# The late mixing placed engine by engine, and the fourth shared group moved behind the experts

## Chip, cores and metric

One core of a Trainium2 chip. The metric is device microseconds of one execution, from outside; the profiled execution's span, from its first to its last instruction, is about 2 us shorter. Engines: PE (TensorE), DVE (VectorE), ACT (ScalarE), POOL (GpSimd), and SP, which here only issues DMAs.

## The reference, cut to what matters

x is 16 x 128 tokens of 256 channels. One decoder layer with three sublayers, each followed by a layernorm of the sum:

```python
x = layernorm(x + lightning_attention(x))          # 16 heads of 128, gate, rms norm, w_out
x = layernorm(x + wkv(w, u, k=x, v=ctx_2048))      # a scan over the 128 tokens of each sequence
x = layernorm(x + moe(x))
# moe: 8 experts, top 2, capacity 320 per expert and choice, hidden 1024, plus a rank-32 path
#   y = gelu(buf @ w1 + b1) @ w2 + b2 + gelu(buf @ wd) @ wu    for the slots of each expert
#   out = sum over the two choices of y[slot] * weight + 0.2 * (the same form, shared, on all tokens)
```

## The kernel before

Every float32 product is made of three float32r matmuls (lead x lead, lead x rest, rest x lead). So each weight and each activation is first split: a cast makes the lead, a subtraction makes the rest.

Tokens are worked in four groups (NG = 4) of 512. In stage 1 (attention, up to about 620 us) the mixing of group g-1, which is the wkv scan, its two layernorms and the router, is spread as 29 named steps (STEPS) over the head pairs of group g. The last group's mixing has no attention left to hide behind. It runs "late", between the units of stage 2.

Stage 2 is a list BLOCKS: shared groups 0 to 3, then experts 0 to 7. A block has 9 units: unit 0 is the rank-32 path, units 1 to 8 are slices of 128 hidden channels. All engines walk the same count n of units. PE does up(n) (L1054, six matmuls of 512 columns for a shared unit, twelve of 320 for an expert's), and three units later (LAG) down(n - 3) (L1061, L1076), which accumulates into y_ps. ACT does gelu(n) twice, into full and into the lead of hid. The rest of hid is a subtraction: on POOL for shared blocks (hidden_rest, L691), on DVE for experts (L1669). DVE evacuates a block (evac, L1652 for shared, L1654 for experts) at unit LAG - 1 of the next one. RING = 5 units of hid and four PSUM banks (up(k) waits for gelu(k - 4)) bound how far PE runs ahead.

Late mixing: one dict LATE gives each step a unit number, the same for all engines; each engine's mixing() does its part when its own count gets there. PE: ms, key0/key1, mix0/mix1, x2T0/x2T1, logits, places. ACT: copies and exponentials. DVE: everything between. POOL: the inverse roots, one multiplication (L680), and the scatters of routed rows to slot_rows in HBM. Those of group 2 are tied to steps 6 to 13 of the late mixing, those of group 3 go two per unit behind places (n = 28 to 31). At n = FIRST * 9 = 36 PE waits for expert 0's rows (load_rows, SP), turns them (turn_slots), does the three downs left over, and goes on. load_rows(e + 1) waits for meta(e) on DVE, which copies weights and targets out of rows_in; for expert 0 it stands at n = 37.

SETS numbers the weight sets: 0 for the shared blocks, 1 to 8 for the experts. While a set is used the next is loaded by SP and split: leads on ACT (w1) and DVE (w2), rests on POOL.

The end: the outputs of experts 0 to 6 go by indirect DMA (send, POOL) to expert_out, those of expert 7 to last_out. When expert 6 is sent, SP loads the two choices of all groups (parts), POOL adds them (add_parts, L821), DVE adds y_all (add_base, L1758). Behind expert 7: evac, five indirect sends, four loads of last_out, and per group combine (L1769 to L1776: add, statistics), POOL inverse root, ACT normalise (L1340), SP store.

Of the kernel before, what the change touches and what calls it, by code (L numbers as in the profile page):

```python
# [70 lines left out]
AT = {name: n for n, name in enumerate(STEPS)}  # L71
assert len(STEPS) <= PLACES * NP


def steps(first, last):

    return range(AT[first], AT[last] + 1)

# [26 lines left out]
def decoder_layer(nc, xT, x, ctxT, wp, wout, norm_w, slope, mix_w, mix_u, gate_w,  # L105
                  w1, b1, w2, wd, wu, out):
    ctx = ExitStack()
    with ctx:
# [47 lines left out]
        mixw_sb, mixu_sb = sb("mixw_sb", [P, CC]), sb("mixu_sb", [P, CC])  # L156
# [73 lines left out]
        with ExitStack() as scope:  # L230
# [39 lines left out]
            "w1_ld0 w1_ld1 wd_ld b1_ld w2_ld0 w2_ld1 wu_ld w1_lead w1_split wd_lead wd_split w2_lead w2_split x2_lead x2_split hid_rest hid_rest_e "  # L270
# [17 lines left out]
        BLOCKS = [("shared", g) for g in range(NG)] + [("expert", e) for e in range(E)]  # L288
# [27 lines left out]
        USE, RESTS, counts = [], [], {"low_rest": 0, "hid_rest": 0, "hid_rest_e": 0}  # L316
        for n in range(NB * UNITS):
            at, u = divmod(n, UNITS)
            USE.append(len(RESTS))
            for _ in columns(at):  # L320
                name = "low_rest" if u == 0 else ("hid_rest_e" if is_expert(at) else "hid_rest")
                counts[name] += 1
                RESTS.append((name, counts[name]))
# [4 lines left out]

        def quarter(t, q):
# [5 lines left out]
        assert set(LATE) == set(STEPS)  # L335
        if LATE["places"] >= FIRST * UNITS:
            LATE["choice"], LATE["places"] = FIRST * UNITS - 1, FIRST * UNITS - 1

        def late_steps(n):
            return [AT[name] for name in STEPS if LATE[name] == n]  # L340

# [19 lines left out]
        def _(sp):  # L361
# [182 lines left out]
            for h in range(2):  # L544
                load_w1(1, h)
            for h in range(2):
                load_w2(1, h)
            load_x2(2)
# [31 lines left out]
        def _(pool):  # L580
# [90 lines left out]
            def mixing(m, at, first_batch=False, late=False):  # L671

                if at == AT["ms"]:
                    inverse_root(ROOTS * m + 1, rms[:], rms_var[:])
                if at in (AT["stats1"], AT["mix1"]):
                    inverse_root(ROOTS * m + (2 if at == AT["stats1"] else 3), rstd[:, 0:GB], var_eps[:, 0:GB])
                if at == AT["quot3"]:
# [3 lines left out]
                n = at - AT["top"]  # L681
                if 0 <= n < K * GB and not first_batch:

                    if n == 0:
                        wait_apart(pool, s["rows_done"], ONE + m, waits)
                    scatter(*divmod(n, K))
# [48 lines left out]
            def group(g, first_batch, ahead=False):  # L735
                for hp in range(NP):
                    def step(place):
                        mixing(g - 1, PLACES * hp + place, first_batch)
# [12 lines left out]

            def hidden_rest(n):
                k = USE[n]
                rest(k + 1, "gelu_done", [h[:, 0:GT] for h in hid[n % RING]], full[k % 4][:], "hid_rest")
# [34 lines left out]

            for n in range(NB * UNITS):  # L790
# [12 lines left out]
                for step in late_steps(n):  # L803
                    mixing(NG - 1, step, late=True)
                sent = n - LATE["places"] - 1
                if LATE["places"] == FIRST * UNITS - 1:
                    if sent == -1:
                        wait_apart(pool, s["rows_done"], ONE + NG, waits)
                        for b in range(GB):
                            for k in range(K):  # L810
                                scatter(b, k)
                elif 0 <= sent < GB:
                    if sent == 0:
                        wait_apart(pool, s["rows_done"], ONE + NG, waits)
                    for k in range(K):
                        scatter(sent, k)
            def add_parts(g):

                pool.wait_ge(s[f"out_ld{g}"], 32)
                first, second = parts[g]  # L820
                g_.tensor_tensor(out=second, in0=first, in1=second, op=ALU.add).then_inc(s["parts_added"], 1)  # L821

            assert is_expert(NB - 1)
            for g in range(NG):
                add_parts(g)
            send(E - 1)
# [14 lines left out]
        def _(pe):  # L841
# [75 lines left out]
            def mixing(m, at, late=False):  # L917

                if at == AT["ms"]:
# [7 lines left out]
                for c, when in enumerate((AT["key0"], AT["key1"])):  # L927
                    if at == when:
# [8 lines left out]
                for c, when in enumerate((AT["mix0"], AT["mix1"])):  # L937
                    if at == when:
# [903 lines left out]
```

## Time and profile before

| what | value |
|---|---|
| runs | 1050.61 us median of 3 (1046.98 to 1051.28) |
| profiled execution | 1052.26 us, its span 1050.3 us |
| granted PE clock, mean | 0.972 |
| PE, DVE, ACT, POOL busy | 92%, 64%, 45%, 51% of the span |

How to read the views: times are from the span's start; a bracket at a row's end is the idle time of the engine ahead of it and what ended it; "x12" is a run of merged instructions; a granted clock of 1.0 is 2.4 GHz.

### The profile page before, as it was taken

The numbers are of one execution on the slowest core, as the hardware profiler recorded it, in microseconds if no ns is written. First come the engines' busy times: TensorE is split into PE (matmuls) and PEld (weight loads), VectorE is DVE, ScalarE is ACT, GpSimd is POOL, SyncE is SP. The second block draws the span as 40 slices with busy tenths as digits, with TensorE's granted clock in tenths as the row PEclk, the third lists the DMA queues.
The fourth block names the chain that finished last, engine by engine and source line by source line (L and its number), as shares of the span: only waits on it lengthen the run. The fifth ranks groups of instructions, "written<-read, shape, count | busy, mean of one in ns | idle before, by whom it ended". The sixth has DMA issues, their size and how long they took to land.

```text
span 1050.3 us, 18582 instructions
## 1 busy us (share of the span) xinstructions
PE 963.0 (92%) x6524; PEld 892.4 (85%) x6528; DVE 676.2 (64%) x1175; ACT 474.5 (45%) x881; POOL 536.8 (51%) x445
## 2 busy tenths in 40 slices
PE   5799999999999999999989997989699999999960
PEld 4699998988998988998878987878699999999960
DVE  3755545679666688666898667954346655556564
ACT  4454543352333342333433343735356666566523
POOL 5675754444323473322764346966525544555453
PEclk9999999999999999999999999999889999999995
DMA  7657567675454553456544531520234333233054
GB/s 254 208 170 266 184 240 235 198 221 172 134 168 162 185 156 119 163 181 204 182 136 143 187 112 53 190 100 31 69 112 126 100 124 107 92 135 108 18 171 167
DMA packets 90510, 159.67 MB, mean 152 GB/s; under 512 B 9246, under 2 KB 41282, under 8 KB 90434
## 3 DMA queue, kind: packets, MB, share of 16 engines
q1 hardware_dynamic: 83842, 138.58, 40.1%
q0 software_dynamic: 6592, 20.08, 5.4%
q8 instruction: 48, 0.79, 0.3%
q14 instruction: 28, 0.23, 0.1%
HBM read 113.91 MB, written 45.76 MB: 152 GB/s over the span
## 4 chain that ended last, share of the span: by engine, by line
PE 73%; DVE 15%; issue 4%; DMA 3%; ACT 2%; POOL 1%; SPq 1%; DVEq 0%; ACTq 0%; POOLq 0%
PE proj_ps L853 19%; PE y_ps L1061 10%; PE val_ps L865 8%; PE y_ps L900 7%; PE proj_ps L1054 7%; PE mixed_ps L887 5%; PE score_ps L877 4%; PE score_ps L1054 3%; PE mixed_ps L1054 3%; PE val_ps L1061 2%; PE turn_ps L914 2%; DVE pre L1406 1%; DVE gated L1371 1%; DVE den L1442 1%; ACT square L1151 1%
## 5 line engine op out<-in xcount | busy, mean ns | idle before, releaser
L853 PE MATMUL proj_ps<-x,w_both 128*128 128x512 f32 x1152 | 295.8, 401 | 10.1 <-DVE x L1556 8.4
L853 PEld LDWEIGHTS proj_ps<-x,w_both 128*128 128x128 f32 x1152 | 209.4, 191 | 48.6 <-DVE x L1556 8.4
L710 POOL TENSOR_TENSOR sq_sum<-sq_sum,square 128x512 f32<-128x512 f32 x64 | 82.7, 1293 | 262.6 <-ACT square L1151 262.0
L691 POOL TENSOR_TENSOR w_p<-w_stage,w_p 128x512 fp32r<-128x512 f32 x72 | 102.9, 1441 | 114.1 <-ACT w_p L1179 79.1
L1061 PE MATMUL y_ps<-w_p,hid 128*128 128x256 f32 x1152 | 153.6, 285 | 2.9 <-DVE hid L1669 1.8
L1061 PEld LDWEIGHTS y_ps<-w_p,hid 128*128 128x128 f32 x1152 | 149.0, 194 | 5.8 <-issue 3.6
L1669 DVE TENSOR_TENSOR hid<-full,hid 128x320 fp32r<-128x320 f32 x128 | 83.8, 666 | 92.1 <-ACT hid L1302 91.7
L1145 ACT ACTIVATE tanh_qk<-proj_ps 128x512 f32<-128x512 f32 x128 | 75.9, 596 | 107.7 <-PE proj_ps L853 107.7
L865 PE MATMUL val_ps<-w_both,x 128*128 128x256 f32 x768 | 104.3, 285 | 6.8 <-DVE v_sb L1353 6.8
L900 PE MATMUL y_ps<-wo_both,gated 128*128 128x256 f32 (+1 forms) x768 | 106.0, 288 | 3.7 <-POOL gated L713 3.7
L900 PEld LDWEIGHTS y_ps<-wo_both,gated 128*128 128x128 f32 x768 | 98.1, 190 | 9.0 <-POOL gated L713 5.0
L865 PEld LDWEIGHTS val_ps<-w_both,x 128*128 128x128 f32 x768 | 96.6, 191 | 8.3 <-DVE v_sb L1353 8.2
L713 POOL TENSOR_TENSOR gated<-gated_full,gated 128x512 fp32r<-128x512 f32 x64 | 97.1, 1517 | 8.4 <-DVE gated L1371 5.1
L1145 ACT ACTIVATE tanh_v<-val_ps 128x512 f32<-128x512 f32 x64 | 38.3, 598 | 134.6 <-PE val_ps L865 134.6
L1054 PE MATMUL proj_ps<-feed,w_p 128*128 128x320 f32 (+1 forms) x480 | 88.5, 331 | 0.0
L1353 DVE SCALAR_TENSOR_TENSOR v_sb<-tanh_v,val_ps 128x512 f32<-128x512 f32 x64 | 43.5, 680 | 67.0 <-ACT tanh_v L1145 66.6
L887 PEld LDWEIGHTS mixed_ps<-masked,v_sb 128*128 128x128 f32 x512 | 65.8, 191 | 18.2 <-DVE masked L1358 11.8
L1054 PEld LDWEIGHTS proj_ps<-feed,w_p 128*128 128x128 f32 x480 | 75.1, 191 | 3.2
L887 PE MATMUL mixed_ps<-masked,v_sb 128*128 128x128 f32 x512 | 68.8, 277 | 8.7 <-DVE masked L1358 6.3
L1353 DVE SCALAR_TENSOR_TENSOR q_sb<-tanh_qk,proj_ps 128x512 f32<-128x512 f32 x64 | 43.8, 684 | 43.2 <-ACT tanh_qk L1145 42.7
L1145 ACT ACTIVATE tanh_g<-proj_ps 128x512 f32<-128x512 f32 x64 | 38.2, 597 | 71.7 <-PE proj_ps L853 71.7
L877 PE MATMUL score_ps<-q_sb,k_sb 128*128 128x128 f32 x512 | 67.7, 275 | 0.2
(245 smaller groups left out, 1601.5 us busy)
## 6 DMA issues: line engine op xcount, KB each, us to landing
w_both<-w_parts SPq DMA_DIRECT2D x72, 512.0 KB, 4.4
w_stage<-in_w SPq DMA_DIRECT2D x36, 512.0 KB, 4.3
w_parts<-w_both SPq DMA_DIRECT2D x24, 512.0 KB, 4.9
w_both<-w_parts SPq DMA_DIRECT2D x48, 256.0 KB, 3.3
wo_both<-wo_parts SPq DMA_DIRECT2D x24, 512.0 KB, 5.2
w_stage<-in_wp SPq DMA_DIRECT2D x24, 256.0 KB, 4.8
slot_rows<-init_row POOLq DMA_DIRECT2D x8, 650.0 KB, 5.0
rows_in<-slot_rows SPq DMA_DIRECT2D x8, 650.0 KB, 4.2
```

The source lines that it names most:

```text
L691: g_.tensor_tensor(out=parts_[1], in0=whole, in1=parts_[0].bitcast(F32), op=ALU.subtract).then_inc(s[done], 1)
L713: g_.tensor_tensor(out=gated[r][1][:], in0=gated_full[:], in1=gated[r][0][:].bitcast(F32), op=ALU.subtract)\
L853: m = nc.tensor.matmul(proj_ps[bank][:], w_slot[i][:, a:a + HD], x_parts[g][k][:, c, :], start=(n == 0), stop=(n == len(products) - 1))
L865: m = nc.tensor.matmul(val_ps[:, b, :], x_parts[g][k][:, c, t:t + T], w_slot[i][:, a:a + 2 * HD], start=(n == 0), stop=(n == len(products) ...
L877: m = nc.tensor.matmul(score_ps[:, t], k_sb[r][:, t], q_sb[r][:, t], start=True, stop=True)
L887: m = nc.tensor.matmul(mixed_ps[:, t], v_sb[:, b, r * HD:(r + 1) * HD], masked[r][:, t], start=True, stop=True)
L900: m = nc.tensor.matmul(y_ps[:, b, :], gated[r][i][:, b * T:(b + 1) * T], w, start=False, stop=(last and i == 1), skip_group_check=True)
L1054: m = nc.tensor.matmul(to, lhs, feed[at % 2][k][:, c, cols], start=(j == 0), stop=(j == len(products) - 1))
L1061: m = nc.tensor.matmul(accs[j], hid[n % RING][i][:, j * P:(j + 1) * P], w2_p[k][:, f * C:(f + 1) * C], start=False, stop=(f == FC - 1 and ...
L1145: nc.scalar.activation(to, of, ACT.Tanh, scale=0.5).then_inc(s[done], 1)
L1353: v.scalar_tensor_tensor(out=to, in0=r, scalar=1.0, in1=ps, op0=ALU.add, op1=ALU.mult).then_inc(s[done], 1)
L1669: v.tensor_tensor(rest, full[k % 4][:, 0:cols.stop - cols.start], lead.bitcast(F32), ALU.subtract) .then_inc(s["hid_rest_e"], 1)
```

## The change

- Block order: shared 0, 1, 2, experts 0 to 7, shared 3. The shared weights are therefore a tenth set, loaded and split again behind expert 7's.
- hidden_rest of shared blocks moves from POOL to DVE.
- LATE becomes a dict per engine, with DVE's steps earlier in places; places goes from n = 27 to 26, choice from 26 to 25. Evacuation of a shared block moves to the head of unit 1.
- In late mixing the arguments of the second pair of exponentials are made by ACT (four Relu with bias) instead of DVE, and all four exponentials stand together at n = 9; the multiplication on POOL becomes four quarters on DVE.
- x2 leads of shared groups 1 and 2 move from DVE to ACT (L1624); load_x2(2) goes ahead of load_w2(1).
- POOL sends the eight scatters of group 2 at n = 5 and the eight of group 3 at n = 26, each in one go. meta(0) moves right behind the split of expert 0's slots. Expert 1's slots are turned at units 3, 5, 7 instead of 2, 4, 6.
- The end: add_parts, add_base and combine of groups 0 and 1 move into the last block; only groups 2 and 3 are combined behind the loop.

```diff
-        BLOCKS = [("shared", g) for g in range(NG)] + [("expert", e) for e in range(E)]
+        BLOCKS = [("shared", g) for g in range(NG - 1)] + [("expert", e) for e in range(E)] + [("shared", NG - 1)]
...
-        LATE = dict(ms=2, sum1=2, stats1=4, x1=4, key0=6, key1=6, top=6, diff=7, keep_arg=8, exp_args=9, keep_arg_d=10,
-                    exp_args_d=10, new_terms=11, num=12, den=13, den_kept=14, num_kept=15, num_new=16, quot1=17, quot2=18,
-                    quot3=19, mix0=21, mix1=21, x2=22, x2T0=24, x2T1=24, logits=25, choice=26, places=27)
+        LATE = dict(
+            PE=dict(ms=2, key0=6, key1=6, mix0=21, mix1=21, x2T0=24, x2T1=24, logits=25, places=26),
+            ACT=dict(key0=6, key1=6, keep_arg_d=7, new_terms=9, x2T0=24, x2T1=24, logits=25),
+            DVE=dict(ms=2, sum1=2, stats1=3, x1=4, top=6, diff=6, keep_arg=7, exp_args=7, new_terms=9, den=10, den_kept=11,
+                     num_kept=11, num_new=12, quot1=15, quot2=17, quot3=19, mix0=21, mix1=21, x2=22,
+                     logits=25, choice=25, places=26),
+            POOL=dict(ms=2, stats1=3, mix1=21))
...
+            SCATTERS, PLACED = 5, 26
             for n in range(NB * UNITS):
                 at, u = divmod(n, UNITS)
-                if u and not is_expert(at):
-                    hidden_rest(n)
...
                 rests_of_weights(at, u)
+                if at == NB - 1 and u in (1, 2):
+                    add_parts(2 * u - 2)
+                    add_parts(2 * u - 1)
                 if u == 3 and at and is_expert(at - 1):
                     send(BLOCKS[at - 1][1])
+                mixing(NG - 1, late_steps("POOL", n))
+                if n in (SCATTERS, PLACED):
+                    wait_apart(pool, s["rows_done"], ONE + NG - (n == SCATTERS), waits)
+                    for b in range(GB):
+                        for k in range(K):
+                            scatter(b, k)
...
+                if late and "keep_arg_d" in now:
+                    act.wait_ge(s["diff_done"], 1)
+                    for c in range(CC):
+                        half_ = slice(c * GT, (c + 1) * GT)
+                        nc.scalar.activation(keep_d[:, half_], diff[:, half_], ACT.Relu, bias=mixu_sb[:, c:c + 1])
+                        nc.scalar.activation(new_d[:, half_], diff[:, half_], ACT.Relu, scale=-1.0, bias=neg_mixu[:, c:c + 1])\
+                          .then_inc(s["clamped"], 1)
...
+            for n in range(NB * UNITS):
+                at, u = divmod(n, UNITS)
+                if n == FIRST * UNITS:
+                    for turn in range(TURNS):
+                        split_slots(0, turn)
+                    meta(0)
+                if u == 1 and at and not is_expert(at - 1):
+                    evac(at - 1)
+                if n == 10:
+                    mixing(NG - 1, ["num"], late=True)
+                if u == 0:
+                    low_rest(n)
+                else:
+                    hidden_rest(n)
+                if u == LAG - 1 and at and is_expert(at - 1):
+                    evac(at - 1)
...
+                for step in late_steps("DVE", n):
+                    mixing(NG - 1, [step], late=True)
+                    if step == "ms":
+                        split_x2(1)
+                if n == 13:
+                    split_x2(2)
+                if at == NB - 2 and u == 4:
+                    split_x2(NG - 1)
+                if at == NB - 1 and 3 <= u < 3 + NG - 1:
+                    add_base(u - 3)
+                if at == NB - 1 and u >= UNITS - 2:
+                    combine(u - UNITS + 2)
+
+            combine(NG - 2)
+            evac(NB - 1)
+            dve.wait_ge(s["down_evac"], TILES[NB])
+            add_base(NG - 1)
+            combine(NG - 1)
```

## Rows read from the trace of the kernel before

**Rows 1.** The page's part 1: busy time, share of the span, instructions.
```profile
PE 963.0 (92%) x6524; PEld 892.4 (85%) x6528; DVE 676.2 (64%) x1175; ACT 474.5 (45%) x881; POOL 536.8 (51%) x445
```

**Rows 2.** Waits of PE, 600 to 780 us: total, times, longest, in us.
```profile
PE turn_ps L914 <- DMA rows_in<-slot_rows: 10.2, 2, 7.2
PE y_ps L1076 <- DVE y_all L1652: 5.1, 2, 3.3
```

**Rows 3.** PE in order of time (start us, us), 640 to 1018 us.
```profile
644.63 2.44 PE L1054 MATMUL mixed_ps<-feed,w_p 128*128 128x512 f32 x6
...
693.85 0.80 PE L914 MATMUL turn_ps<-ident,mix 128*128 128x128 f32 x4 [0.62 <-POOL mix L680]
...
728.64 1.59 PE L1061 MATMUL y_ps<-w_p,hid 128*128 128x256 f32 x12
...
731.46 1.59 PE L1061 MATMUL y_ps<-w_p,hid 128*128 128x256 f32 x12
...
743.02 1.08 PE L914 MATMUL turn_ps<-ident,rows_in 128*128 128x128 f32 x4 [3.01 <-DMA rows_in<-slot_rows]
...
751.07 1.92 PE L1054 MATMUL proj_ps<-feed,wd_p 128*128 128x320 f32 x12
...
946.99 1.92 PE L1054 MATMUL proj_ps<-feed,wd_p 128*128 128x320 f32 x12
...
978.89 1.04 PE L1054 MATMUL score_ps<-feed,wd_p 128*128 128x320 f32 x6
...
1009.94 5.99 PE L1061 MATMUL y_ps<-w_p,hid 128*128 128x256 f32 x48 [1.84 <-DVE hid L1669]
```

**Rows 4.** Busy time of each engine between the key copies and the mix.
```profile
645.60:693.70 48.10, 42.48 (x253) 37.48 (x251) 43.66 (x34) 27.77 (x38) 38.94 (x32) 0.96 0.46 162
```

**Rows 5.** Groups of DVE in that stretch: busy us, mean ns, idle before.
```profile
L1456 DVE RECIPROCAL keep_e<-keep_e 128x256 f32<-128x256 f32 x4 | 6.8, 1732 | 0.0
...
L1652 DVE SCALAR_TENSOR_TENSOR y_all<-y_ps,y_all 128x256 f32<-128x256 f32 x8 | 2.8, 404 | 0.0
L1433 DVE TENSOR_SCALAR new_d<-top 128x1024 f32<-128x1024 f32 x1 | 2.6, 2603 | 0.0
...
L1421 DVE TENSOR_TENSOR keep_e<-diff,step_w 128x1024 f32<-128x1024 f32 x1 | 2.2, 2192 | 0.0
```

**Rows 6.** ACT in order of time, around the first exponential.
```profile
656.84 1.28 ACT L1166 ACT_TABLE_LOAD   x1
658.13 1.06 ACT L1166 ACTIVATE keep_e<-keep_e 128x1024 f32<-128x1024 f32 x1
```

**Rows 7.** DVE in order of time: end of places, meta(0), combines.
```profile
718.90 0.16 DVE L1517 COPY row<-best 128x8 f32<-128x8 f32 x1
...
756.50 1.23 DVE L1717 COPY target_f<-rows_in 128x2 f32<-128x2 f32 x1
...
1030.63 1.23 DVE L1769 TENSOR_TENSOR ctx_sb<-step_w,ctx_sb 128x1024 f32<-128x1024 f32 x1 [9.92 <-DMA step_w<-last_out]
...
1040.21 1.23 DVE L1769 TENSOR_TENSOR new_d<-new_e,new_d 128x1024 f32<-128x1024 f32 x1
```

**Rows 8.** POOL in order of time: scatters, the last send of expert 6, add_parts.
```profile
721.42 1.07 POOL L667 DMA_INDIRECT slot_rows<-row,slot_at  x1 [0.17 <-issue]
...
735.93 0.97 POOL L667 DMA_INDIRECT slot_rows<-row,slot_at  x1 [0.30 <-ACT hid L1302]
...
995.83 0.97 POOL L765 DMA_INDIRECT expert_out<-x,target  x1 [0.30 <-issue]
...
1003.64 2.41 POOL L821 TENSOR_TENSOR ctx_sb<-step_w,ctx_sb 128x1024 f32<-128x1024 f32 x1 [5.52 <-DMA ctx_sb<-expert_out]
```

**Rows 9.** SP's DMA issues in order of time (start us, issue us).
```profile
738.69 0.39 SPq L539 DMA_DIRECT2D rows_in<-slot_rows  x1
...
759.54 0.39 SPq L539 DMA_DIRECT2D rows_in<-slot_rows  x1
...
1026.64 0.36 SPq L573 DMA_DIRECT2D step_w<-last_out  x1
```

More of the change, by code:

```diff
@@ L70, with steps_at @@
          "num_kept num_new quot1 quot2 quot3 mix0 mix1 x2 x2T0 x2T1 logits choice places").split()
[L71 to L77, printed above, removed]
+PLACE = {name: n for n, name in enumerate(STEPS)}
+assert max(PLACE.values()) < PLACES * NP
+def steps_at(place):
+    return [name for name in STEPS if PLACE[name] == place]
 def wait_apart(eng, sem, value, waits):
@@ L1028, in _ @@
                 for hp in range(NP):
[L1029 removed]
+                    pair(g, hp, hp == NP - 1, lambda place: mixing(g - 1, steps_at(PLACES * hp + place)), first=(hp == 0))
             banks = [proj_ps[0], proj_ps[1], score_ps, mixed_ps]
@@ L1114, in _ @@
             outs(NG * NP - 1, 1, True)
-            for step in late_steps(2):
-                mixing(NG - 1, step, late=True)
+            mixing(NG - 1, late_steps("PE", 2), late=True)
             pe.wait_ge(s["gated_done"], ONE + 2 * NP * NG)
@@ L1135, in _ @@
                     downs += 1
-                if is_expert(at + 1) and at + 1 > FIRST and u in (2, 4, 6):
-                    turn_slots(BLOCKS[at + 1][1], u // 2 - 1)
-                for step in late_steps(n):
-                    mixing(NG - 1, step, late=True)
+                if turns_at(at, u) is not None:
+                    turn_slots(*turns_at(at, u))
+                mixing(NG - 1, late_steps("PE", n), late=True)
         @block.scalar
@@ L1328, in _ @@
                     y_out(NG - 1)
+                if n in LEAD_AT:
+                    lead_x2(LEAD_AT[n])
                 leads_of_weights(at, u)
-                if is_expert(at + 1) and at + 1 > FIRST and u in (2, 4, 6):
-                    copy_slots(BLOCKS[at + 1][1], u // 2 - 1)
-                for step in late_steps(n):
-                    mixing(NG - 1, step, late=True)
+                if turns_at(at, u) is not None:
+                    copy_slots(*turns_at(at, u))
+                mixing(NG - 1, late_steps("ACT", n), late=True)
             for g in range(NG):
@@ L1602, in group @@
                 for hp in range(NP):
-                    pair(g, hp, lambda place: mixing(g - 1, PLACES * hp + place), ends=last and hp == NP - 1)
+                    pair(g, hp, lambda place: mixing(g - 1, steps_at(PLACES * hp + place)), ends=last and hp == NP - 1)
                     if last and hp == 2:
@@ L1758, in add_base, with combine @@
                 v.tensor_tensor(second, second, y_all[:, g * GB:(g + 1) * GB, :], ALU.add).then_inc(s["base_added"], 1)
-            for g in range(NG - 1):
-                add_base(g)
-            evac(NB - 1)
-            add_base(NG - 1)
-            for g in range(NG):
+            def combine(g):
                 first, second = parts[g]
@@ L1809, in sets @@
         own = [lay(f["L0_ffn_s" + name])]
-        return own + [lay(f["L0_ffn_" + name][e]) for e in range(E)]
+        return own + [lay(f["L0_ffn_" + name][e]) for e in range(E)] + own
     def thrice(w):
```

232 lines of the change are left out of this document (104 added, 128 removed).

## The prediction, on record before the changed kernel was run

> **What bounds the kernel now.** I read the page's busy shares first: PE is busy for 963 of 1050.3 us [rows 1], and no other engine comes near. So only three things can move the time: PE work, PE idle time, and what lies outside PE's work. The change leaves PE's count of matmuls alone, so I went for the gaps. Between 600 and 780 us PE waits twice for the rows of an expert (10.2 us, the longer 7.2) and twice for an evacuation of a shared block (5.1 us) [rows 2]. The PE rows show the price behind a gap: six 512-column matmuls take 2.44 us at 644.63, right behind a wait, where a whole unit of up and down takes 731.46 - 728.64 = 2.82 us at full clock, so about 1.4 each [rows 3]. That is 1.2 GHz against 2.4, for about 4 us each time, or some 2 us lost. The 7 blocks from 751.07 to 978.89 take 227.8 us; a later one takes 978.89 - 946.99 = 31.9 us, so the first took 227.8 - 6 x 31.9 = 36.4 us [rows 3]. Behind PE's last matmul, about 1017.4 us (1009.94 with 48 matmuls in 5.8 us, then twelve more at 0.12), come 33 us in which PE does nothing: evacuation, five sends, the load of last_out, four combines, the stores.
>
> So the change attacks two places: the drain at the end, and the stretch between the attention and the first expert. In the second the shared block that was moved had also covered the latency of the router.
>
> **Step 1, the late mixing up to the mix turn.** Between the key copies and the end of the mix multiplication lie 48.1 us, of which DVE is busy 43.66 [rows 4]: here DVE sets the pace and not PE. What goes: the arguments of the second exponentials, four instructions with one at 2603 ns among them [rows 5], 4.5 us together; the lead of x2, 1.7. What comes: in units 7 to 19 eleven rests of 128x512. One of 128x1024 with two SBUF inputs takes 1.23 us alone [rows 7] and 2.19 beside POOL [rows 5], so the half costs 0.6 to 1.1 alone or disturbed, and POOL's own price of about 1.5 is the upper bound; I take 0.7, as POOL will be quiet: 7.7 us. Four multiplications of 128x256 add 0.4 each, 1.6. What becomes cheaper: eight DVE operations of this stretch ran beside a POOL subtraction, 0.9 to 2.3 us over their quiet price, like the 2192 ns of L1421 against 1.23 [rows 5, 7]. POOL's rests were what disturbed them; about 8 us. Sum: 43.7 - 6.2 + 7.7 + 1.6 - 8.1 = 38.7 us of DVE work. To that come waits that the new order has: all four exponentials stand behind gelu(9) and one table load, so the first pair is there 1.28 + 2.1 us after it, some 5 us after DVE gave its arguments [rows 6]; and evac(0) and evac(1), now at the head of unit 1, wait for PE's last down, 3.5 us together. Sum 47 us, one less than 48.1. With the clock losses behind two new small PE gaps (down(12), down(13) wait for their rest behind the mixing steps, 2 us each) I give the mix turn a gain of 1.5 us, between -1 and +4, key copies 1 us earlier included: 692.3 instead of 693.85 [rows 3]. The 5.1 us of evacuation waits go [rows 2], but PE then waits for DVE instead, so this is no gain of its own.
>
> ACT pays four Relu of 0.6 us, two leads of 1.0 and saves two table loads of 1.28 [rows 6]: 2 us more work, beside slack. By the trace the exponential starts 1.29 us after the start of its table load [rows 6]. The Trainium skill (ScalarE: Activation LUTs, What ACT_TABLE_LOAD costs) says that a switch costs a drain of 1.38 us more, 2.66 in all, which would make the two saved loads worth 5.3 us instead of 2.6; the rows don't show such a drain, and I go by the rows.
>
> **Step 2, router to expert 0's rows.** Before, routing ended at 718.90 + 0.16 = 719.1 [rows 7]. In the changed kernel 1.5 us come from step 1; the split of x2 for group 3, 1.9 us between logits and choice, is gone; a disturbed operation in choice gives 1.0; a rest and a weight lead, 1.2, are now ahead. That gives 719.1 - 1.5 - 1.9 - 1.0 + 1.2 = 715.9. Now eight scatters run at once: 0.97 + 0.30 = 1.28 us each [rows 8], so the last starts at 715.9 + 0.2 + 7 x 1.28 = 725.1. From the last scatter's start to the load it took 738.69 - 735.93 = 2.8 us, from the load's issue to the turn 743.02 - 738.69 = 4.3 us [rows 3, 8, 9]. The turn comes at 732.2, against 743.02. PE has nothing left between: it stands from about 713 to 732, 19 us, with downs 24 to 26 queued behind the turn. Then, as before, 751.07 - 743.02 = 8.05 us of turns and three downs at the lower clock, and the first expert unit starts at 740.2 instead of 751.07: 10.9 us gained (7 to 14). So of the 9 x 2.82 = 25.4 us of work that leave this place, PE loses more than half in the new wait.
>
> **Step 3, expert 1's rows.** The load at 759.54 comes right behind meta(0), which starts at 756.50 [rows 7, 9], and PE's 7.2 us wait is for it [rows 2]. Now meta(0) stands right behind the split of the slots, at about -2 us from the first unit; the load goes at +1, lands at +5, and the first turn is at unit 3, +8. The wait and its slow clock go. A first block without it takes 31.9 less three downs of 1.8, 26.5, and up to 1 us of gelu: 27.3 instead of 36.4, 9.1 gained (0 if the load is held by something else, then 36).
>
> Sum of steps 2 and 3: 20.0 us. Experts 1 to 7 keep their 31.9; the last needs no slots turned, 1.0 less. So the shared block now last starts at T = 978.89 - 20.0 + 31.9 - 1.0 = 989.8 us.
>
> **Step 4, the last block and the end.** Without waits its ups end at T + 24.2 (9 x 1.4, expert 7's last three downs 5.4, five shared downs 6.2), and the last four downs take 5.8. POOL has in this block: a w2 rest at T + 0.4, add_parts 0 and 1 (2.41 each [rows 8]) to 6.5, a w1 and a w2 rest to 9.7 (held by ACT and DVE leads of unit 1), add_parts 2 and 3 to 14.5, then send(7): the last of five starts at 14.7 + 4 x 1.28 = 19.9. With 2.5 us of landing SP can load last_out at T + 22.4, and the first is usable 1030.63 - 1026.64 = 4.0 later, T + 26.4 [rows 7, 9]. But combine(0) stands at unit 7 on DVE, ahead of hidden_rest of unit 8, and waits for it. A combine takes (1040.21 - 1030.63) / 3 = 3.2 us [rows 7]; so that rest ends at T + 30.4, and PE, finished with its ups at 24.2, stands 6 us and begins its last 5.8 us at the low clock: T + 38. Before, this wait was 1.84 us [rows 3]. Then the second half of the evacuation (two of 404 ns [rows 5]), add_base 1.23, and from the start of the last combine to the end 1050.3 - 1040.21 = 10.1 us [rows 7]: T + 50.2. Combines 1 and 2 (6.4 us) lie beside the last downs. The second load and split of the shared weights (four w1, four w2 rests on POOL, the leads, 2.2 MB) goes where every expert's did, and in rows POOL is half idle there; rest_w2's last quarter stands behind the sends at T + 22, and PE asks for it at 24: hidden, with 2 us to spare.
>
> 989.8 + 50.2 = 1040.0 us of span, against 1050.3. The profiled execution was 1052.26 for that span, 2 more, and the median of the runs is 1.65 below the profiled one: 1040.4. I say 1040, 1.0% faster.
>
> **Rivals.** *The ending is not held (15%).* If the sends go 2.5 us earlier (POOL's rests of unit 1 in time, add_parts overlapped), combine(0) finds its data at unit 7, PE goes on at T + 26.6 at full clock, and the end is some 6 us earlier: 1034. For it: only 2 us are missing. Against: the POOL queue is full by its own rows.
>
> *Expert 1's rows still hold PE (8%).* If the load is late for another reason (SP stands behind load_wd(2) to load_w1(2), or DVE reaches meta late), 9.1 us stay: 1049, no change by the bound below.
>
> *The drain is longer (10%).* Scatters beside a full write queue; landing took 2.8 us, and a us on each of scatter start, landing and load gives 5 more: 1046.
>
> *DVE becomes the bound (9%), slower.* Place: the late mixing, n = 3 to 26. If the rests cost DVE 1.57 us, POOL's bound, instead of 0.7 (11 x 0.87 = 9.6 us in the stretch) and its other operations stay as slow as now (8.1), the mix turn comes 17.7 us later than in my sum, and everything behind it: 1058. It decides from 12 us on, as there my gain is used up. For it: DVE is already busy 43.66 of 48.1 us [rows 4]. Against: what disturbs DVE are POOL's subtractions, and the change removes 24 of them. By the Trainium skill (SBUF — State Buffer, Who interferes with whom) an operation with two SBUF inputs on DVE is blocked by a GpSimd one that reads SBUF, and by the order of issue; 1.23 against 2.19 us agrees [rows 5, 7]. Under that rule every moved rest could be held by whatever POOL still does there, which is this rival.
>
> **The numbers.** Forecast 58%, the rivals 15, 8, 10 and 9%. The range 1030 to 1050 takes in the forecast (its own bounds: step 1 and 2 give -3 to +4, step 4 -6 to +3), the unheld ending and the two mild rivals, and leaves the slower one out. Faster means under 1045.4, slower over 1055.9 (0.5%, what a measurement of this kernel can tell): the forecast and the unheld ending, and some of the drain, give 0.78 faster; 0.14 within; 0.08 slower.
>
> **What would show it.** A PE wait for rows_in of about 19 us near 713; no second such wait; expert blocks of 31.9 us as before; the tensor wait for a hid rest of some 5 us right ahead of the last 48 matmuls, with a VectorE wait for last_out in front of it; 12 to 13 us from PE's last matmul to the end. DVE rests of 128x512 at 0.7 us. I am wrong in direction if the mix turn comes after 704 us, or the rests take over 1.3 us.

## The result, and the profile after

The changed kernel takes **1042.23 us** (median of 13 runs, 1038.74 to 1045.21) against 1048.76 for the kernel before (13 runs, 1046.35 to 1051.35, the first three among them): ratio 0.9935, 95% interval 0.9921 to 0.9948. That is 6.5 us faster, where I forecast 1040 and 10.6 us. Some 1.9 us of the difference are the baseline: my forecast stood on the first three runs, 1050.61, and against 1048.76 it would have read 0.8%.

The profiled execution took 1043.79 us, its span 1042.0, the mean granted clock 0.976. Part 1 of its page (busy time, share, instructions), to be read against [rows 1]:

```profile
PE 961.3 (92%) x6528; PEld 890.3 (85%) x6528; DVE 687.7 (66%) x1212; ACT 477.8 (46%) x890; POOL 504.4 (48%) x421
```

PE's work is the same. DVE has 11.5 us more, POOL 32.4 less. PE's waits, first from 600 to 780 us, where [rows 2] showed two waits for rows and two for an evacuation:

```profile
PE turn_ps L913 <- DMA rows_in<-slot_rows: 19.9, 1, 19.9
PE y_ps L1060 <- DVE hid L1693: 3.8, 3, 2.1
PE turn_ps L913 <- DVE x L1400: 2.3, 1, 2.3
PE turn_ps L913 <- DVE mix L1478: 1.8, 1, 1.8
PE mixed_ps L1053 <- POOL w_p L703: 1.5, 1, 1.5
```

PE in order of time, the rows that answer to [rows 3]:

```profile
641.82 0.63 PE L913 MATMUL turn_ps<-ident,x 128*128 128x128 f32 x4 [2.25 <-DVE x L1400]
...
692.94 0.63 PE L913 MATMUL turn_ps<-ident,mix 128*128 128x128 f32 x4 [1.80 <-DVE mix L1478]
...
731.96 1.09 PE L913 MATMUL turn_ps<-ident,rows_in 128*128 128x128 f32 x4 [19.86 <-DMA rows_in<-slot_rows]
...
739.55 1.04 PE L1053 MATMUL mixed_ps<-feed,wd_p 128*128 128x320 f32 x6
...
766.06 1.04 PE L1053 MATMUL proj_ps<-feed,wd_p 128*128 128x320 f32 x6
...
988.28 1.53 PE L1053 MATMUL mixed_ps<-feed,wd_p 128*128 128x512 f32 x6
...
1020.95 8.56 PE L1060 MATMUL y_ps<-w_p,hid 128*128 128x256 f32 x48 [7.82 <-DVE hid L1693]
```

Read it as stations: mix turn, rows turn, first expert unit, second expert block, start of the last block (T in the prediction, 988.28), last downs. The last block from all sides, POOL first, then SP, then DVE:

```profile
998.83 2.38 POOL L802 TENSOR_TENSOR keep_e<-diff,keep_e 128x1024 f32<-128x1024 f32 x1
1001.16 2.86 POOL L802 TENSOR_TENSOR new_d<-new_e,new_d 128x1024 f32<-128x1024 f32 x1
1004.17 1.00 POOL L773 DMA_INDIRECT last_out<-x,target  x1 [0.15 <-issue]
1005.47 1.41 POOL L773 DMA_INDIRECT last_out<-x,target  x1 [0.30 <-issue]
...
1010.68 0.98 POOL L773 DMA_INDIRECT last_out<-mix,target  x1 [0.30 <-issue]
```

```profile
1012.93 0.36 SPq L583 DMA_DIRECT2D step_w<-last_out  x1
```

```profile
1016.93 1.23 DVE L1757 TENSOR_TENSOR ctx_sb<-step_w,ctx_sb 128x1024 f32<-128x1024 f32 x1 [3.38 <-DMA step_w<-last_out]
...
1020.12 0.68 DVE L1693 TENSOR_TENSOR hid<-full,hid 128x512 fp32r<-128x512 f32 x1
...
1031.60 1.22 DVE L1757 TENSOR_TENSOR new_d<-new_e,new_d 128x1024 f32<-128x1024 f32 x1
```

The chain is plain: two add_parts, five sends, the load, combine(0) waiting on DVE for it, and behind combine(0) the last hidden rest that PE stands for.

Where the 8.3 us of span between the two profiled executions lie (before 751.07, 36.4 for the first block, 1050.3 [rows 3]): up to the first expert unit 11.5 less, in the first expert block 9.9 less, from the second block to the end 13.1 more. In the first of these a loss of 1.8 is contained that is no part of the change: the first late unit started at 622.66 against 620.87, with a lower granted clock in the first 100 us.

### The profile page after: what moved, and what is told of

It is laid out like the page before. It is cut to its first block, busy times and chain, and to the rows that moved or that the text cites. A ratio compares the mean times of both kernels' runs of the same rounds, so it can differ in the third digit from the quotient of the medians.

```text
span 1042.0 us, 18600 instructions
## 1 busy us (share of the span) xinstructions
PE 961.3 (92%) x6528; PEld 890.3 (85%) x6528; DVE 687.7 (66%) x1212; ACT 477.8 (46%) x890; POOL 504.4 (48%) x421
## 4 chain that ended last, share of the span: by engine, by line
PE 75%; DVE 12%; issue 5%; POOL 3%; ACT 2%; DMA 2%; SPq 0%; DVEq 0%; POOLq 0%; ACTq 0%
PE proj_ps L852 19%; PE y_ps L1060 12%; PE val_ps L864 8%; PE y_ps L899 7%; PE proj_ps L1053 7%; PE mixed_ps L886 5%; PE score_ps L876 4%; PE mixed_ps L1053 4%; PE score_ps L1053 3%; PE val_ps L1060 2%; PE turn_ps L913 2%; POOL slot_rows L677 1%; DVE gated L1384 1%; DVE pre L1419 1%; DVE den L1459 1%
## 5 line engine op out<-in xcount | busy, mean ns | idle before, releaser
L852 PE MATMUL proj_ps<-x,w_both 128*128 128x512 f32 x1152 | 296.1, 401 | 10.9 <-DVE x L1578 9.0
L703 POOL TENSOR_TENSOR w_p<-w_stage,w_p 128x512 fp32r<-128x512 f32 x80 | 114.2, 1438 | 124.2 <-ACT w_p L1187 77.2
L1693 DVE TENSOR_TENSOR hid<-full,hid 128x320 fp32r<-128x320 f32 (+1 forms) x160 | 110.6, 703 | 90.9 <-ACT hid L1314 90.1
L1060 PE MATMUL y_ps<-w_p,hid 128*128 128x256 f32 x1152 | 156.5, 289 | 11.7 <-DVE hid L1693 11.7
L1060 PEld LDWEIGHTS y_ps<-w_p,hid 128*128 128x128 f32 x1152 | 151.1, 197 | 15.2 <-issue 10.8
L1053 PE MATMUL proj_ps<-feed,w_p 128*128 128x320 f32 (+1 forms) x480 | 91.9, 329 | 0.0
```

The lines of the kernel that those rows point to most:

```text
L703: g_.tensor_tensor(out=parts_[1], in0=whole, in1=parts_[0].bitcast(F32), op=ALU.subtract).then_inc(s[done], 1)
L852: m = nc.tensor.matmul(proj_ps[bank][:], w_slot[i][:, a:a + HD], x_parts[g][k][:, c, :], start=(n == 0), stop=(n == len(products) - 1))
L1053: m = nc.tensor.matmul(to, lhs, feed[at % 2][k][:, c, cols], start=(j == 0), stop=(j == len(products) - 1))
L1060: m = nc.tensor.matmul(accs[j], hid[n % RING][i][:, j * P:(j + 1) * P], w2_p[k][:, f * C:(f + 1) * C], start=False, stop=(f == FC - 1 and ...
L1693: v.tensor_tensor(rest, full[k % 4][:, 0:cols.stop - cols.start], lead.bitcast(F32), ALU.subtract) .then_inc(s["hid_rest"], 1)
```

## The experiments

In "block back" kernels shared block 3 stands ahead of the experts again. "To first unit" is the time from the first late unit to the first expert unit, which leaves out what the attention did in that run. Each ratio is to the runs of the kernel before that were made beside it (their medians lay between 1048.30 and 1048.76), so it is not the quotient of two medians of the table.

| kernel | us, median | ratio to before, interval | to first unit | first expert block |
|---|---|---|---|---|
| before | 1048.76 | | 130.2 | 36.4 |
| before, meta(0) early | 1043.92 | 0.9948 [0.9929, 0.9967] | 127.3 | 30.6 |
| the same, evacuation early | 1042.57 | 0.9953 [0.9935, 0.9971] | 131.8 | 26.5 |
| **after** | 1042.23 | 0.9935 [0.9921, 0.9948] | 116.9 | 26.5 |
| after, meta(0) late | 1049.47 | 1.0009 [0.9994, 1.0024] | 116.9 | 34.2 |
| after, rests on POOL | 1049.83 | 1.0011 [0.9998, 1.0024] | 126.4 | 26.5 |
| after, combines late | 1040.04 | 0.9912 [0.9896, 0.9928] | | |
| after, sends first | 1038.89 | 0.9907 [0.9891, 0.9924] | | |
| after, both | 1038.16 | 0.9893 [0.9874, 0.9912] | | |
| after, block back | 1031.06 | 0.9825 [0.9804, 0.9845] | 117.4 | 26.5 |
| block back, rests on POOL | 1043.01 | 0.9942 [0.9924, 0.9961] | 130.5 | 26.5 |
| block back, spread | 1029.48 | 0.9818 [0.9801, 0.9834] | | |
| block back, spread, repaired | **1025.68** | 0.9776 [0.9756, 0.9796] | 114.0 | 26.5 |

### The place of meta(0)

```diff
                     for turn in range(TURNS):
                         split_slots(0, turn)
-                    meta(0)
...
+                if n == FIRST * UNITS + 1:
+                    meta(0)
                 for step in late_steps("DVE", n):
```

This one is the changed kernel with the old place:

> The changed kernel with meta(0) back at the end of unit 1 of expert 0. Theory A: the first expert block goes from 26.5 to 33 to 36 us and the gain over the kernel before falls from 6.5 us to between -3 and 0: 1049 to 1052, ratio 1.000 to 1.003. Theory B: no more than 2 us slower than the changed kernel, ratio under 0.996.

Measured: 1049.47, 7.2 us over the changed kernel; all of its gain gone. The second wait for rows is back, 5.50 us at 751.08, and the first block is 34.2 us instead of 26.5. Step 3 is shown.

The early place alone, in the kernel before:

> The kernel before with one edit: meta(0) directly behind the split of expert 0's slots. Theory A (the two profiles: first expert block 36.4 us before, 26.5 after; everything early 13.3 us earlier, the end 13.2 us longer): nearly the whole gain of the change is this one placement, so the kernel before with it alone gains 9 us (7 to 10), ratio 0.991, and its PE wait of 7.2 us for rows_in is gone. Theory B (the gain is the ending that was moved beside the last block; this wait is only replaced by the next one, such as gelu or the weights of set 1): within 2 us of before, the first block still over 33 us.

Measured: 4.6 us under the 1048.47 of the kernel before beside it, half of what I expected. The 7.2 us wait went, but the block was 30.6 us, for what had been hidden behind it came out (PE, that run). The 127.3 us to the first unit in the table flatters this kernel: the rows turned 121.9 us behind the first late unit, as in the kernel before (122.2), and only what follows, up to the first unit, took 5.4 us at the full granted clock where it had taken 8.05 [rows 3].

```profile
755.83 1.17 PE L1076 MATMUL y_ps<-wu_sb,low_sb 98*128 98x256 f32 x4 [2.25 <-DVE y_all L1652]
```

So in the change this gain needs its neighbour, the evacuation at the head of unit 1. Next, both in the kernel before:

```diff
+                if u == 1 and at and not is_expert(at - 1):
+                    evac(at - 1)
                 if u == 0:
                     low_rest(n)
...
-                if at and u == LAG - 1:
+                if u == LAG - 1 and at and is_expert(at - 1):
                     evac(at - 1)
```

> The kernel before with meta(0) directly behind the split of expert 0's slots (as in the run before, 1043.9) and the evacuation of a shared block at the head of unit 1 instead of behind the rest of unit 2. Theory A (in the run with meta alone the first expert block was still 30.6 us, since the evacuation of shared block 3 was the next thing to be late, 2.25 us plus clock): both waits gone, the first block takes 26.5 us, some 4 us less than with meta alone, 1040. Rival B: the evacuation ahead of the rest of unit 1 makes that rest late, and the wait only changes its name: 1043 to 1044.

Measured: the block is 26.5 us as theory A had it, and the time is unchanged all the same (the two intervals lie over each other). The 4 us came back ahead of it, 3.0 before the rows turn (124.9 us behind the first late unit) and 1.5 behind it, where the clock was low again. PE's waits from 600 to 800 us in that run:

```profile
PE turn_ps L914 <- DVE x L1387: 5.3, 1, 5.3
PE y_ps L1061 <- POOL hid L691: 4.4, 4, 2.8
PE turn_ps L914 <- POOL mix L680: 3.5, 1, 3.5
```

In the run with meta(0) alone the mix wait was 0.3 and those for POOL's rests 2.6. An evacuation that stands early makes DVE wait for PE's last down (2.1 us at the first of them), and the late mixing queues behind it. Why the changed kernel, which has the same early evacuation, loses less by it was not tested.

### The rests on DVE

```diff
-                name = "hid_rest" if u else "low_rest"
+                name = "low_rest" if u == 0 else ("hid_rest_e" if at >= FIRST else "hid_rest")
...
+                if u and at < FIRST:
+                    k = USE[n]
+                    rest(k + 1, "gelu_done", [h[:, 0:GT] for h in hid[n % RING]], full[k % 4][:], "hid_rest")
                 if n % 2 and n < 2 * QUARTERS:
                     rest_w2(0, n // 2)
...
                 if u == 0:
                     low_rest(n)
-                else:
+                elif at >= FIRST:
                     hidden_rest(n)
```

> The changed kernel with the rests of hid of shared blocks 0 to 2 back on GpSimd; shared block 3 keeps them on VectorE. Theory A (GpSimd's subtractions slow VectorE's two-input operations, 2.19 us instead of 1.23, about as much as the rests cost it): the mix turn comes 0 to 4 us later than 692.9, the time within -1 and +4 us of the changed kernel. Theory C (VectorE is overfull with the rests, 24 of 0.69 us = 16.6 us): the mix turn comes 4 us or more earlier and the kernel is 3 us or more faster than the changed one.

Measured: 1049.83, 7.6 us slower than the changed kernel, more than any theory had. The cause that theory A names is there, and so are others. DVE's groups between 640 and 700 us in this run (busy, mean ns, idle before):

```profile
L1689 DVE TENSOR_TENSOR low_sb<-full,low_sb 32x512 fp32r<-32x512 f32 x2 | 6.3, 3140 | 2.1 <-ACT full L1311 2.1
L1462 DVE TENSOR_TENSOR_SCAN den<-keep_e,new_e 128x1024 f32<-128x1024 f32 x1 | 3.3, 3322 | 0.0
...
L1468 DVE TENSOR_TENSOR mix<-top,num 128x1024 f32<-128x1024 f32 x1 | 2.2, 2199 | 0.0
```

and in the changed kernel, between 645 and 693 us:

```profile
L1693 DVE TENSOR_TENSOR hid<-full,hid 128x512 fp32r<-128x512 f32 x12 | 8.1, 684 | 1.5 <-ACT hid L1314 1.3 <-DVE diff L1435 0.2
...
L1686 DVE TENSOR_TENSOR low_sb<-full,low_sb 32x512 fp32r<-32x512 f32 x2 | 3.2, 1590 | 0.4 <-ACT full L1308 0.4
...
L1459 DVE TENSOR_TENSOR_SCAN den<-keep_e,new_e 128x1024 f32<-128x1024 f32 x1 | 2.3, 2286 | 0.0
...
L1465 DVE TENSOR_TENSOR mix<-top,num 128x1024 f32<-128x1024 f32 x1 | 1.2, 1226 | 0.0
```

The same multiplication costs 1.23 us alone and 2.20 beside POOL's subtractions. The Trainium skill (SBUF — State Buffer, Who interferes with whom) has a VectorE operation with two SBUF inputs blocked while GpSimd reads SBUF; these two rows agree. Another cause is order on POOL: its rests stood behind eight scatters sent in one go, and PE waited for them. PE in that run:

```profile
642.61 1.08 PE L916 MATMUL turn_ps<-ident,x 128*128 128x128 f32 x4 [5.14 <-DVE x L1403]
...
655.21 2.59 PE L1063 MATMUL y_ps<-w_p,hid 128*128 128x256 f32 x12 [3.20 <-POOL hid L703]
...
684.02 2.90 PE L1056 MATMUL score_ps<-feed,wd_p 128*128 128x512 f32 x6 [4.02 <-issue]
```

The first row is the key turn, whose wait is 2.25 us in the changed kernel. The last is up(18), which stood until x2 of group 2 was split on the slower DVE at 682.71. How much of the 7.6 us each of these takes was not separated.

### Where the shared block stands

Shared block 3 back ahead of the experts, nine weight sets as before, the tail in the order of the kernel before, all else as changed:

```diff
-        BLOCKS = [("shared", g) for g in range(NG - 1)] + [("expert", e) for e in range(E)] + [("shared", NG - 1)]
+        BLOCKS = [("shared", g) for g in range(NG)] + [("expert", e) for e in range(E)]
...
+                if n == 25:
+                    split_x2(NG - 1)
```

> The changed kernel with the shared block 3 back ahead of the experts (nine weight sets, add_parts, add_base and combine behind the loop as before; its x2 split at unit 25); the late mixing, the rests on VectorE and the early meta(0) stay. Theory A: the router's latency (PE waits 19.9 us in the changed kernel) goes under the shared block again, first expert unit at about 743 instead of 739.6, and the end behind expert 7 is 13 us shorter: 1033 (1030 to 1036), ratio 0.985, so the moved block itself costs 9 us. Theory B (moving the block is where the gain comes from): 1045 or slower, ratio over 0.996.

Measured: **1031.06, 11 us faster than the changed kernel**. The headline part of the change is a loss, the rest of it gains more than the whole. PE in this run has no wait for rows:

```profile
732.00 0.60 PE L914 MATMUL turn_ps<-ident,rows_in 128*128 128x128 f32 x4
...
737.39 1.92 PE L1054 MATMUL proj_ps<-feed,wd_p 128*128 128x320 f32 x12
...
983.43 1.04 PE L1054 MATMUL mixed_ps<-feed,w_p 128*128 128x320 f32 x6
986.27 5.99 PE L1061 MATMUL y_ps<-w_p,hid 128*128 128x256 f32 x48 [1.79 <-DVE hid L1694]
```

and SP issued the load of the rows at

```profile
723.85 0.39 SPq L549 DMA_DIRECT2D rows_in<-slot_rows  x1
```

With the 4.3 us from load to turn [rows 3, 9] the rows could have been turned at 728.2, and PE came at 732.00. So with the block in place the router has 3.9 us to spare. Without it PE would come 25.4 us earlier, at 706.6, and stand until 728.2: 21.6 of the 25.4 us are cover. What the trade leaves is in the table: 117.4 us to the first expert unit with 27 + 9 shared units, 116.9 with 27. At the end the drain behind the last expert up is 1026.7 - 984.3 = 42.4 us (983.43 and 0.88 for its matmuls), in the changed kernel 53.7 from T. The 25.4 us of shared work that moved there hid 14.1 us of drain and lengthened the end by 11.3. The edit moves the block, its second weight set and the order of the end together; the last block's experiments below show how much the order has in it.

To see whether the cover also saves the rests' place:

> The changed kernel with shared block 3 ahead of the experts (1031.1) and the rests of the shared blocks back on GpSimd. Theory A (what the rests on GpSimd disturb on VectorE lengthens the late mixing, as in the run with shared block 3 last, where it cost 7.6 us, all of it seen again at expert 0's rows): with the shared block in front of the experts the router has 25 us of cover, so a router that is some 6 us late no longer shows, and only the PE waits for the rests and for the mix turn cost: 1034 to 1037. Rival B (the late mixing's PE waits are the whole price): the full 7.6 us, 1038.5. Rival C (VectorE is relieved of 24 rests and PE gains): 1031 or less.

Its edit is the one shown for the rests. Measured: 1043.01, 12 us slower than with the rests on DVE. All theories missed, B least. The rows did come in time, but cover for the router is none for PE's own waits:

```profile
PE y_ps L1064 <- POOL hid L703: 6.3, 2, 3.5
PE turn_ps L917 <- DVE x L1404: 5.1, 1, 5.1
PE score_ps L1057 <- issue: 4.0, 1, 4.0
```

PE's waits from 623 to 780 us sum to 17.2 us, in the run with the rests on DVE to 8.4, and the mean granted clock there is 0.95 against 0.99. The longest of a rest, 3.45 us at 734.49, is a rest behind the second eight scatters.

### The last block

Step 4 had missed, so its two suspects were moved, one at a time and then both.

```diff
-                if at == NB - 1 and u >= UNITS - 2:
-                    combine(u - UNITS + 2)
...
-            combine(NG - 2)
+            for g in range(NG - 1):
+                combine(g)
             evac(NB - 1)
```

> The changed kernel with the combines of groups 0 and 1 taken out of units 7 and 8 of the last block; groups 0 to 2 are combined on VectorE behind the last hidden rest and ahead of the last evacuation. Theory A (combine(0), waiting for last_out ahead of hidden_rest of unit 8, holds PE's last 48 downs: 7.82 us of wait, and 8.56 instead of some 5.8 us for the downs themselves at the lower clock): the 7.8 us wait goes, the downs start some 26.6 us behind the start of the block instead of 32.7 and take 6 us. VectorE then has three combines of 3.2 us from the landing of last_out on (28.7), evacuates at 38.3 and starts the last combine at about 40 instead of 43.3: 3 us shorter, 1039. Rival B (VectorE's own row of combines sets the end, wherever they stand): the PE wait goes, the time doesn't move, 1042 within 1 us. Rival C: slower by the 1.5 us of the add_base and evacuation that now come late, 1044.

```diff
-                if at == NB - 1 and u in (1, 2):
-                    add_parts(2 * u - 2)
-                    add_parts(2 * u - 1)
+                if at == NB - 1 and u == 1:
+                    add_parts(0)
+                    add_parts(1)
                 if u == 3 and at and is_expert(at - 1):
                     send(BLOCKS[at - 1][1])
+                if at == NB - 1 and u == 4:
+                    add_parts(2)
+                    add_parts(3)
...
-                if at == NB - 1 and 3 <= u < 3 + NG - 1:
+                if at == NB - 1 and 3 <= u < 3 + NG - 2:
                     add_base(u - 3)
...
+            add_base(NG - 2)
             combine(NG - 2)
```

> The changed kernel with GpSimd's order in the last block turned round: send(7) right behind the rests of unit 2, the parts of groups 2 and 3 added in unit 4 instead of 2, and add_base(2) behind the loop. Theory A (the landing of last_out is late because two add_parts of 2.4 us and their waits stand ahead of the five sends): the first send goes some 10.5 us behind the block's start instead of 15.9, last_out is there 5 us earlier, at 23.7, combine(0) holds the last downs by 3 us or less instead of 7.8, and the kernel gains 4 to 5 us: 1037.5. Rival B (what makes the sends late is the evacuation of expert 7, or the load stays late behind other DMAs): first send within 1 us of where it was, time the same, 1042. Rival C: the parts that are now added late, and the w2 rest behind them, hold PE's last downs instead: 1042 or more, with a wait for w_p or base.

Both edits together:

> The changed kernel with both repairs of its last block: send(7) ahead of the parts of groups 2 and 3 (alone 1038.9), and no combine in units 7 and 8 (alone 1040.0). Theory A (the last block has two limits in a row, the landing of last_out and the order in front of PE's last downs): the last downs start without a hold, last_out is there some 5 us before the combines, and the last combine starts some 2 us earlier than with the sends alone: 1036.5. Rival B (VectorE's row of combines, evacuation and add_base sets the end): 1038.9 as with the sends alone. In either case it stays over the 1031 of the version with the shared block in front: what remains is the time that the block takes where it is not needed as cover.

| from the start of the last block, us | after | combines late | sends first | both |
|---|---|---|---|---|
| first send | 15.9 | 15.9 | 10.7 | 10.8 |
| load of last_out | 24.7 | 24.6 | 18.9 | 18.9 |
| PE's wait ahead of the last downs | 7.82 | 2.17 | 4.45 | 2.17 |
| last downs start | 32.7 | 27.0 | 29.3 | 27.0 |
| the 48 downs | 8.56 | 7.49 | 8.49 | 7.47 |
| end | 53.7 | 51.4 | 50.4 | 50.7 |
| median, us | 1042.23 | 1040.04 | 1038.89 | 1038.16 |

Combines late: nearest to theory A, with 2.2 us in the medians where 3 were expected (the two intervals overlap a little; the end in the table came 2.3 us earlier). Sends first: theory A in kind; the load came 5.8 us earlier, more than I had thought, and the kernel gained 3.3, less; combine(0) started at 1013.13, still ahead of the last rest. Both together: rival B. PE's hold is gone and last_out is early, yet the end lies 50.7 us behind the block's start, as with the sends alone; the 0.7 us between the medians are inside the spread of the runs. The row of four combines, the evacuation and add_base(3) on DVE sets the end there. The tail order is thus worth 3 to 4 us, and the best of these kernels stays 7 us above the one with the block in front.

### Toward a better kernel

With the block in front, PE's late-mixing waits have nothing to hide in, so I spread DVE's steps:

```diff
-                     num_kept=11, num_new=12, quot1=15, quot2=17, quot3=19, mix0=21, mix1=21, x2=22,
+                     num_kept=12, num_new=13, quot1=15, quot2=17, quot3=18, mix0=21, mix1=21, x2=22,
...
-                if n == 13:
+                if n == 16:
                     split_x2(2)
```

> The changed kernel with shared block 3 back ahead of the experts (1031.1 in its run), and VectorE's late mixing spread more evenly: num_kept at n = 12 instead of 11, num_new and the first quotient at 13 instead of 12, the last quotient at 18 instead of 19, the split of x2 for group 2 at 16 instead of 13. There the PE had waits of 0.48, 1.27 and 2.10 us for hidden rests and 1.80 for the mix turn, with cover for none of them. Theory A (PE is the bound in this stretch, so each wait is worth its time and some clock): the waits of 1.27, 2.10 and 1.80 go, 5 us and up to 1 of clock: 1025.5. Rival B: VectorE is full there, so the waits move by two units and stay: 1030 to 1032.

Measured: 1029.48, neither. The mix wait and one of the rests went, but two others came, one my own doing:

```profile
651.93 1.65 PE L1054 MATMUL mixed_ps<-feed,w_p 128*128 128x512 f32 x6 [1.45 <-POOL w_p L703]
...
677.62 2.00 PE L1054 MATMUL score_ps<-feed,wd_p 128*128 128x512 f32 x6 [2.75 <-issue]
```

PE runs three units ahead, so x2 that unit 18 wants has to be split by about n = 15. Repaired, with the first scatters behind the w2 rests:

```diff
-            SCATTERS, PLACED = 5, 26
+            SCATTERS, PLACED = 9, 26
...
-                if n == 16:
+                if n == 14:
                     split_x2(2)
```

> The spread version of the run before (1029.5) with the split of x2 for group 2 at n = 14 instead of 16, and the eight scatters of group 2 at n = 9 instead of 5. In that run PE waited 2.75 us for the split (up(18) had no x2) and 1.45 us for a w2 rest that stood behind the scatters on GpSimd. Theory A (both are PE idle time in a stretch where PE is the bound): both go, with their clock, and the time falls by about 5 us to 1024.5. Rival B: VectorE is so full that the hidden rest behind the split is late instead (2 us): 1027. Rival C: the scatters at n = 9 delay the write of row for x2 and with it the router: more than 1029.

Measured: 1025.68 (1025.51 to 1025.85), close to theory A: 23.0 us under the 1048.65 of the kernel before beside it, and 16.6 us under the changed one. Its mix turn comes without a wait:

```profile
685.85 0.60 PE L914 MATMUL turn_ps<-ident,mix 128*128 128x128 f32 x4
...
734.44 1.91 PE L1054 MATMUL proj_ps<-feed,wd_p 128*128 128x320 f32 x12
```

## Why the prediction came out as it did

**The direction was right. The size was 2.2 us off in the medians (1040 forecast, 1042.23 measured) and 2.0 in the span, and that it was so close is in part luck: I had T 1.5 us too late and what follows 3.5 us too short, and the attention's 1.8 us in this execution had already made the first of these smaller.**

*Step 1.* Mix turn at 692.94, forecast 692.3. With the 1.8 us of the attention taken off, it came 2.7 us earlier than before, not 1.5. But the gain lies elsewhere than I had it. The key turn waited 2.25 us, where the kernel before has

```profile
643.04 1.09 PE L914 MATMUL turn_ps<-ident,x 128*128 128x128 f32 x4 [5.26 <-DVE x L1387]
```

That is 3 us, of which I had taken 1, and it comes from the moved rests: with them on POOL the wait is 5.14. The stretch behind it, from DVE's first scan to its last mix multiplication, did not become shorter:

```profile
643.59:692.80 49.21, 40.41 (x45) 0.97 0.46 158
```

DVE is busy 40.4 us there for my 38.7 (43.66 before [rows 4]), the rests at 684 ns for my 0.7 us; its waits for PE's last downs ahead of the two evacuations were 5.5 us for my 3.5. So 49.2 us stand against 48.1 before, where my sum had 47. Not in my sum was the 1.5 us wait of PE for a w2 rest behind the first eight scatters. The 2 us lost that I put on every gap of PE were not the same each time: in the kernel before the granted clock was 0.50 from 642.98 to 646.39 behind the key turn's wait, and from 759.03 to 769.27 around the second wait for rows. ACT's saved table loads cost what the rows said: the load at 652.18, the exponential at 653.48, 1.30 later. The drain of 1.38 us that the Trainium skill (ScalarE: Activation LUTs, What ACT_TABLE_LOAD costs) adds is not in these rows; the prediction went by the rows.

*Step 2.* PE's wait 19.86 us for 19, the rows turn at 731.96 for 732.2, the first expert unit at 739.55 for 740.2. These held, but the attribution did not. I wrote "10.9 us gained" as what is left of 25.4 us of work less the new wait. The run with the block back has the same time to the first expert unit, so the gain belongs to the late mixing and the early rows; moving the block gave nothing here. I had never priced the change without its headline part.

*Step 3.* First block 26.5 us for 27.3, meta(0) at 737.63, the load at 738.68, no second wait. Shown from both sides: 7.2 us by its removal from the changed kernel, 4.6 by its addition to the one before.

*Step 4.* This step failed, by 3.5 us in the end (53.7 behind T, forecast 50.2), though its mechanism stood. Its terms: the first send at T + 15.9 for 14.7, mostly as two of the add_parts took 2.85 us for 2.41; the five sends 1.63 us apart on the mean for the 1.28 of a quiet stretch [rows 8], 1.4 us more, since three of them began beside a hidden rest that the change had put on DVE (last section); so the load went at T + 24.7 for 22.4; landing (2.3 for 2.5) and load to use (4.0) as taken. Last, PE's downs ended 8.7 us behind the last rest, 8.56 us for the 48 of them with a granted clock of 0.50 over the first 5.86, where I had taken 7.6. From PE's last matmul to the end it was 12.5 us, as forecast.

*The rivals.* "The ending is not held" promised 6 us if the sends went 2.5 earlier. Sent 5 us earlier, the kernel gained 3.3, since the rival left out that DVE's own row of combines ends last. "DVE becomes the bound" did not come: the rests took 0.68 us on DVE in the late mixing, where POOL ran hardly a subtraction beside them. In the last block, beside add_parts and the rests of weights on POOL, single ones took 1.09 to 1.89. Of the two mild ones neither came: expert 1's rows held nothing, and the scatters landed as sized. That the change contains a part that loses 11 us, 7 of them with the best order tried in the last block, was among none of my cases.

## What to carry to other kernels

A block that fills a dependency's latency is worth what it covers, even if the same block could also fill a hole elsewhere: compute when the waiting engine would arrive without it and when its data can be there (here 706.6 and 728.2), and compare with the hole at the other end (14 of 25 us filled). Price a change made of many edits also without its headline, for the small ones may carry the gain. And when a wait is removed, look at what was hidden behind it (the evacuation), and at what a step that is moved early makes wait in its own queue.

## What the runs showed of the hardware that I had not expected

- An issue of an indirect DMA on GpSimd is held by a VectorE operation with two SBUF inputs that runs when it begins. In the changed kernel's last block, DVE and POOL:

```profile
1007.10 0.68 DVE L1693 TENSOR_TENSOR hid<-full,hid 128x512 fp32r<-128x512 f32 x1
...
1008.84 0.69 DVE L1693 TENSOR_TENSOR hid<-full,hid 128x512 fp32r<-128x512 f32 x1
```

```profile
1007.19 1.43 POOL L773 DMA_INDIRECT last_out<-x,target  x1 [0.30 <-issue]
1008.93 1.45 POOL L773 DMA_INDIRECT last_out<-mix,target  x1 [0.30 <-issue]
```

  Each issue ends 0.84 or 0.85 us behind the end of the subtraction that ran when it began; a quiet one takes 0.97. With the sends 5 us earlier, four of the five began beside no such operation and took 0.97 to 1.00; the fifth began at 1003.72 beside an add_base that ended at 1004.58, and took 1.71. It holds in all 13 traces: 253 issues began with more than 0.15 us of such an operation still to run and ended 0.84 to 0.89 us behind it, and none of the 194 that began with DVE idle took more than 1.07.
- The length of PE's wait ahead of its last 48 downs does not tell what they cost. Behind 1.79 to 1.84 us they took 5.98 to 6.00 us, behind 1.90 us 7.47 (block back, rests on POOL), behind 2.17 us 7.47 and 7.49, behind 4.45 us 8.49; but behind 7.76 us 7.24 (rests on POOL) and behind 7.82 us 8.19 (meta(0) late) and 8.56 (after). What differs is how much of them ran at a granted clock of 0.50: none in the first case, 3.42 us from 1004.35 on in the second, the first 2.86 us in the run of 7.24 and the first 5.86 in that of 8.56. What sets that moment is open.
- The attention part, whose code is the same in all of them, moved the first late unit between 618.6 and 623.7 us from one kernel to another; in the slowest the granted clock of the first 100 us was 0.95, in a fast one 1.00. Profiled spans of two kernels should be compared from a station behind it.
